# Graph attention and expert layers: pairs and single items in the edge loop

**Trace summary.** The page is one execution under the profiler, slowest core; times in us unless marked ns, Lnnn a source line. Parts: engine busy times, 40 slices in busy tenths (PEclk is TensorE's granted clock), DMA queues, the critical chain, the costliest instruction groups (busy, mean ns, idle before and its releaser), DMA issues. The chain is left out here.

```text
span 5757.8 us, 71899 instructions
## 1 busy us (share of the span) xinstructions
PE 3226.4 (56%) x12879; PEld 2360.6 (41%) x12880; DVE 2900.7 (50%) x7388; ACT 1672.6 (29%) x3669; POOL 3447.8 (60%) x3727
## 2 busy tenths in 40 slices
PE   5555555555555555554445555555555555547994
PEld 4434343444444444443333343433333333335672
DVE  6545554555555555555445554555555555553344
ACT  4222222222222222222223333333333333321222
POOL 5666666666666666665666666666666666635422
PEclk7776776766777766676777767767777677768997
DMA  5444444444444444444444444444444444453324
GB/s 152 119 116 117 116 116 115 117 116 116 116 116 116 116 116 116 116 111 106 118 120 121 121 124 119 121 121 121 121 121 121 121 121 121 121 152 116 98 82 160
DMA packets 327512, 686.29 MB, mean 119 GB/s; under 512 B 78480, under 2 KB 154392, under 8 KB 327165
## 3 DMA queue, kind: packets, MB, share of 16 engines
q0 software_dynamic: 175456, 482.08, 32.2%
q1 hardware_dynamic: 151401, 203.05, 12.4%
q10 hardware_dynamic: 596, 0.53, 0.0%
HBM read 618.23 MB, written 75.11 MB: 120 GB/s over the span
## 5 line engine op out<-in xcount | busy, mean ns | idle before, releaser
L1084 POOL DMA_INDIRECT rows<-table,idx x3296 | 3126.5, 949 | 1808.4 <-issue 968.6
L1233 PE MATMUL bank<-rows,hit 128*128 128x260 f32 (+1 forms) x6656 | 2335.6, 512 | 1492.2 <-DVE acc L1343 816.9
L1233 PEld LDWEIGHTS bank<-rows,hit 128*128 128x128 f32 x6656 | 1624.0, 257 | 1968.3 <-DVE acc L1343 844.3
L1343 DVE TENSOR_TENSOR acc<-acc,bank 128x260 f32 (+1 forms) x1664 | 699.2, 420 | 1274.3 <-remote 665.0
L1116 ACT ACTIVATE arg<-arg 128x32 f32<-128x32 f32 (+1 forms) x416 | 91.1, 219 | 3308.3 <-DVE arg L1323 2429.8
L1330 DVE TENSOR_TENSOR rows<-rows,bank 128x1024 f32<-128x1024 f32 x832 | 974.8, 1213 | 54.2 <-ACT rows L1119 32.8
L1220 PE MATMUL bank<-du,hit_t 128*128 x3328 | 318.9, 181 | 837.7 <-DVE bank L1308 750.0
L1294 DVE TENSOR_TENSOR hit<-bank,dst_loc 128x256 f32<-128x256 f32 x1664 | 696.0, 419 | 89.6 <-issue 83.1
L1220 PEld LDWEIGHTS bank<-du,hit_t 128*128 128x128 bf16 x3328 | 255.1, 102 | 1024.9 <-issue 940.2
L1308 DVE TENSOR_REDUCE bank<-bank 128x64 f32<-128x192 f32 (+1 forms) x416 | 118.8, 286 | 921.0 <-remote 784.1
L1110 ACT ACTIVATE hit_t<-gap,ones 128x1024 bf16<-128x1024 bf16 x416 | 477.6, 1148 | 45.0 <-issue 0.8
(11 more groups left out here) (256 smaller groups left out, 2124.4 us busy)
## 6 DMA issues: line engine op xcount, KB each, us to landing
loc<-loc_row SPq DMA_DIRECT2D x416, 256.0 KB
rows<-table,idx POOLq DMA_INDIRECT x3296
sent<-zeros SPq DMA_DIRECT2D x208, 66.3 KB
xe<-sent SPq DMA_DIRECT2D x106, 128.5 KB
got<-back SPq DMA_DIRECT2D x96, 128.0 KB, 3.5
fw<-in_L_ffn_W SPq DMA_DIRECT2D x16, 512.0 KB, 9.0
table<-acc POOLq DMA_DIRECT2D x49, 130.0 KB
table<-acc SPq DMA_DIRECT2D x49, 128.5 KB
```

The lines of the kernel that those rows point to most:

```text
L1084: pool.indirect_dma_start(rows[:, way, n, 0:R], None, table, bass.IndirectOffsetOnAxis(idx[:, way, n:n + 1], 0)).then_inc(rows_in[way], 16)
L1233: last = nc.tensor.matmul(sum_bank[m][:, 0:R], hit[:, way, n, :], rows[:, way, n, 0:R], start=(n == m * PAIR), stop=(n == (m + 1) * PAIR - 1))
L1343: nc.vector.tensor_tensor(kp.acc[:, t, 0:R], kp.acc[:, t, 0:R], sum_bank[m][:, 0:R], ALU.add).then_inc(added, 1)
```

**Timings so far.**

- time, median of 3: 5763.14 us (5763.11 to 5764.21)
- the profiled execution: time, span: 5759.51 us, 5757.8 us
- busy: GpSimd, TensorE, VectorE, ScalarE: 3447.8, 3226.4, 2900.7, 1672.6 us
- DMA packets, bytes: 327512, 686.29 MB
- mean granted TensorE clock: 0.721 of full speed

**Reference program.**

```python
def gat(x, src, dst, W, a_src, a_dst, b, heads, concat):   # N = 6250 nodes, 256 features
    h = (x @ W).reshape(n, heads, -1)
    al_s, al_d = einsum('nhf,hf->nh', h, a_src), einsum('nhf,hf->nh', h, a_dst)
    e = leaky_relu(al_s[src] + al_d[dst], 0.2)              # 200000 edges sorted by dst
    ex = exp(e - segment_max(e, dst)[dst])
    alpha = ex / (segment_sum(ex, dst)[dst] + 1e-16)
    out = segment_sum(h[src] * alpha[:, :, None], dst)      # the scatter by destination
    return (out.reshape(n, -1) if concat else out.mean(1)) + b

x = x + gat(elu(gat(layernorm(x), 4 heads)), 1 head)        # every node also has an edge to itself
# then 8 experts of 256 -> 512 -> 256 on layernorm(x), the best 2 of each node, weighted by softmax
x = x + sum over the two of weight * (gelu(z @ w1 + b1) @ w2 + b2)
```

**Change tried.** A step now has six items that form three pairs and two items that are summed singly: five sums in four banks taken in turn, five additions. Each tile's items are divided by the plan into pairs and singles so that no empty items are needed within the tiles: 1616 items, 202 steps a layer. SyncE broadcasts the destination places of two steps in one transfer into a buffer that holds two times two steps, and clears the rows of `sent` for two steps in one transfer. The work of a finished tile rides three turns later instead of four, and one more tile is finished behind the loop. The two expert results of a node are stored in adjacent rows of `back` and read back in one transfer.

```diff
-PAIRS = (WINDOWS + NT - 1 + NT) // 2
-STEPS = -(-2 * PAIRS // (SETS * ST)) * SETS
+STEPS = -(-(WINDOWS + NT - 1) // (2 * ST)) * 2
+PAIRED = 6
+UNITS = ((0, 1), (2, 3), (4, 5), (6,), (7,))
+HALVES = ((0, 1), (2, 3, 4))
...
+                def pair_items():
+                    dve.wait_ge(excess_spread, 1)
+                    done.then_wait(tt(under[:, :], less[:, 0, :], kp.bank[4][0:NT, 128:128 + NT], ALU.mult))
+                    done.then_wait(nc.vector.tensor_reduce(least[:, 0:1], under[:, :], AX.X, ALU.min))
...
-    HALF = ST // PAIR // 2
-    LAG = 4
+    SUMS = len(UNITS)
+    LAG = 3
...
-        loc = b.sb(f"loc_{layer}", [P, 2, ST * P], BF16)
+        loc = b.sb(f"loc_{layer}", [P, 2, 2, ST * P], BF16)
...
-                def load(s, way, turn):
-                    if not early(s):
-                        sp.wait_ge(gap_ready, s - 1)
-                    step_rows = kp.loc_row[bass.ds(s * ST, ST), :]
-                    sp.dma_start(loc[:, way, :], step_rows.rearrange("i w -> (i w)").unsqueeze(0).to_broadcast(
-                        [P, ST * P])).then_inc(loc_in[way], 16)
-                    if clear is not None:
-                        sp.dma_start(clear[bass.ds(s * CLEAR, CLEAR), :], zeros[0:CLEAR, :]).then_inc(sent_zeroed, 16)
+                def load_loc(s, way):
+                    if not number(s) or s >= SETS:
+                        sp.wait_ge(gap_ready, s - 2)
+                    two_steps = kp.loc_row[bass.ds(s * ST, 2 * ST), :]
+                    sp.dma_start(loc[:, way // 2, :, :].rearrange("p a e -> p (a e)"),
+                                  two_steps.rearrange("i w -> (i w)").unsqueeze(0).to_broadcast([P, 2 * ST * P])
+                                  ).then_inc(loc_in[way // 2], 16)
+
+                def clear_rows(s):
+                    sp.dma_start(clear[bass.ds(s * CLEAR, 2 * CLEAR), :].rearrange("(a p) f -> p a f", a=2),
+                                 zeros[0:CLEAR, :].unsqueeze(1).to_broadcast([CLEAR, 2, D + 1])
+                                 ).then_inc(sent_zeroed, 16)
...
                 def sum_rows(s, way, half):
                     pe.wait_ge(scaled, s * PIECES + half + 1)
-                    for m in range(half * HALF, (half + 1) * HALF):
-                        if not number(s) or s >= 1:
-                            pe.wait_ge(added, (s - 1) * 2 * HALF + m + 1)
-                        for n in range(m * PAIR, (m + 1) * PAIR):
-                            last = nc.tensor.matmul(sum_bank[m][:, 0:R], hit[:, way, n, :], rows[:, way, n, 0:R],
-                                                    start=(n == m * PAIR), stop=(n == (m + 1) * PAIR - 1))
+                    for m in HALVES[half]:
+                        if not number(s) or s * SUMS + m >= 4:
+                            pe.wait_ge(added, s * SUMS + m - 3)
+                        for n in UNITS[m]:
+                            last = nc.tensor.matmul(sum_bank[(way + m) % 4][:, 0:R], hit[:, way, n, :], rows[:, way, n, 0:R],
+                                                    start=(n == UNITS[m][0]), stop=(n == UNITS[m][-1]))
                     last.then_inc(summed, 1)
...
                     if far:
                         make_hit(s + 2, later, 3)
+                    if follows:
+                        add_sum(s - 1, way - 1, 4, tiles)
                     if ahead:
                         for piece in range(PIECES):
                             scale_rows(s + 1, nxt, piece)
...
-                    for a in range(2):
-                        sp.dma_start(got[0:few(t), j, a, :], kp.back[bass.ds((t + a * NT + SLOT_TILES) * P, few(t)), :]).then_inc(got_in[j], 16)
+                    sp.dma_start(got[0:few(t), j, :, :],
+                                 kp.back[bass.ds((2 * t + SLOT_TILES) * P, 2 * few(t)), :].rearrange(
+                                     "(p a) d -> p a d", a=2)).then_inc(got_in[j], 16)
```

More of the change, by code:

```diff
@@ L51 @@
 BIG = 1.0e30
-ROUND = float(1 << 23)
+ROUND = float(3 << 22)
 SLOT_TILES = (2 * N + EXPERTS * (P - 1)) // P
@@ L224, in start_phase @@
         low = b.sb("low", [P, NT + 1], F32)
-        item = b.sb("item", [P, BLOCKS], F32)
+        single = b.sb("single_item", [P, 1], F32)
+        single_2 = b.sb("single_item_of_two", [P, ST - PAIRED], F32)
         below = b.sb("below", [rows, NT + 1, SPLIT], F32)
@@ L230, in start_phase @@
         length = b.sb("length", [NT, NT + 1], F32)
-        even = b.sb("even_length", [NT, NT + 1], F32)
+        half = b.sb("half_length", [NT, NT + 1], F32)
         key = b.sb("key", [NT, NT + 1], F32)
[L233 to L236, removed]
+        less = b.sb("less", [NT, 3, NT], F32)
+        rank = b.sb("rank", [NT, 1], F32)
+        items_to = b.sb("items_to", [NT, 2], F32)
+        most = b.sb("most_pairs_to", [NT, 2], F32)
+        allowed = b.sb("allowed_pairs", [NT, 1], F32)
+        excess = b.sb("excess", [NT, 1], F32)
+        excess_diag = b.sb("excess_diag", [NT, NT], F32)
+        under = b.sb("excess_under", [NT, NT], F32)
+        least = b.sb("least_excess", [NT, 2], F32)
+        paired = b.sb("paired_to", [NT, 2], F32)
+        single_to = b.sb("single_to", [NT, 2], F32)
+        place_of = b.sb("low_and_offsets", [NT + 1, 3], F32)
         tile_id = b.sb("tile_id", [NT, 1], F32)
         by_rank = b.sb("tile_by_rank", [NT, NT], F32)
-        item_row = b.sb("item_row", [NT, BLOCKS * P], F32)
         past = b.sb("item_past", [NT, BLOCKS * P], F32)
-        within = b.sb("item_within", [NT, BLOCKS * P], F32)
+        within = b.sb("item_within", [NT + 1, BLOCKS * P], F32)
         tile_f = b.sb("tile_f", [P, BLOCKS], F32)
@@ L282, in start_phase @@
         items_placed = b.sem("items_placed")
+        place_set = b.sem("place_columns_set")
+        excess_ready = b.sem("excess_ready")
+        excess_spread = b.sem("excess_spread")
         within_ready = b.sem("within_ready")
@@ L324, in _ @@
                                allow_small_or_imprecise_dtypes=True).then_inc(const_done, 1)
-                nc.gpsimd.iota(item[:, :], [[P, BLOCKS]], base=0, channel_multiplier=1,
-                               allow_small_or_imprecise_dtypes=True).then_inc(const_done, 1)
+                nc.gpsimd.iota(by_step(within, NT + 1)[:, :, 0:PAIRED], [[PAIRED, BLOCKS * P // ST], [1, PAIRED]], base=0,
+                               channel_multiplier=0, allow_small_or_imprecise_dtypes=True).then_inc(const_done, 1)
+                nc.gpsimd.iota(by_step(within, NT + 1)[:, :, PAIRED:ST], [[ST - PAIRED, BLOCKS * P // ST], [1, ST - PAIRED]],
+                               base=0, channel_multiplier=0, allow_small_or_imprecise_dtypes=True).then_inc(const_done, 1)
                 nc.gpsimd.iota(low_key[:, 0:NT], [[P, NT]], base=0, channel_multiplier=0,
@@ L495, in rank_tiles @@
                                                                   ALU.mult, ALU.add))
-                    done.then_wait(ts(even[:, :], length[:, :], 0.5, 0.25, ALU.mult, ALU.add))
-                    done.then_wait(nc.vector.tensor_single_scalar(even[:, :], even[:, :], ROUND, ALU.add))
-                    done.then_wait(ts(even[:, :], even[:, :], -ROUND, 2.0, ALU.add, ALU.mult))
+                    done.then_wait(ts(half[:, :], length[:, :], 0.5, -0.25, ALU.mult, ALU.add))
+                    done.then_wait(nc.vector.tensor_single_scalar(half[:, :], half[:, :], ROUND, ALU.add))
@@ L499, in rank_tiles @@
+                    done.then_wait(nc.vector.tensor_single_scalar(half[:, :], half[:, :], -ROUND, ALU.add))
                     done.then_wait(ts(less[:, 0, :], key[:, 0:NT], key[:, NT:NT + 1], None, ALU.is_lt))
-                    done.then_wait(tt(less[:, 1, :], less[:, 0, :], even[:, 0:NT], ALU.mult))
-                    done.then_wait(nc.vector.tensor_reduce(rank[:, :], less[:, :, :], AX.X, ALU.add))
-                    done.then_wait(tt(end[:, :], rank[:, 1:2], even[:, NT:NT + 1], ALU.add))
@@ L503, in rank_tiles @@
-                    tt(place_of[:, 1:2], start[:, NT:NT + 1], rank[:, 1:2], ALU.subtract).then_inc(within_ready, 1)
+                    tt(less[:, 1, :], less[:, 0, :], length[:, 0:NT], ALU.mult)
+                    done.then_wait(tt(less[:, 2, :], less[:, 0, :], half[:, 0:NT], ALU.mult))
+                    nc.vector.tensor_reduce(rank[:, :], less[:, 0, :], AX.X, ALU.add)
+                    nc.vector.tensor_reduce(items_to[:, 0:1], less[:, 1, :], AX.X, ALU.add)
+                    done.then_wait(nc.vector.tensor_reduce(most[:, 0:1], less[:, 2, :], AX.X, ALU.add))
@@ new lines, in rank_tiles @@
+                    tt(items_to[:, 1:2], items_to[:, 0:1], length[:, NT:NT + 1], ALU.add)
+                    done.then_wait(tt(most[:, 1:2], most[:, 0:1], half[:, NT:NT + 1], ALU.add))
+                    done.then_wait(ts(allowed[:, :], items_to[:, 1:2], PAIRED / 2.0 / ST, 0.5 / ST - 0.5, ALU.mult, ALU.add))
+                    done.then_wait(nc.vector.tensor_single_scalar(allowed[:, :], allowed[:, :], ROUND, ALU.add))
```

(89 more changed lines are left out.)

19 lines of the change are left out of this document (9 added, 10 removed).

**Estimate beforehand.** GpSimd was taken to set the pace of the two edge layers, 12.0 us a step of 8 items. 5763 - 144 + 12 = 5631 us, a little less for fewer transfers: 5625 us, range 5530 to 5690.

**Effect.** About level: a run takes 0.3% more time than it did.

The changed kernel takes 5781.70 us (median of 13 runs, 5772.43 to 5783.97) against 5763.14 us (5757.66 to 5767.31): a ratio of 1.003, with a 95% interval of 1.0022 to 1.0039. It is slower by 19 us, where 138 us less were forecast.

The account below looks back on a forecast made before the run.

Parts of the forecast that it names:

- The gain of the removed steps: Both edge layers: 208 steps a layer become 202, so 12 steps at 12.0 us, 144 us, leave the path.
- The step of the prediction that failed: VectorE in the edge loops: of 170 us for 404 fifth additions, only 5 to 10% lengthens the time, 10 to 15 us.
- The rival named in the prediction: Edge loops: all 0.42 us and tighter bank reuse lengthen every step, 170 against 144 us, about 5790 us; slower 0.12.
- Transfers of two steps: SyncE's broadcasts: half as many may shorten the common stops; counted as nothing, yet a little taken off, 5631 to 5625 us.
- The small terms: Outside the steps: tiles left behind each loop and longer plan cost some 5 us; last phase's joined reads return about that.

**Why the prediction was wrong, and which parts of it held.**

**The gain of the removed steps was right, and under-sized.** The forecast took 12 steps of 12.0 us off the path, 144 us. With the two single items summed as a pair again (wrong where they belong to different tiles), so that the fifth sum and addition are gone, 202 steps a layer took 5571.3 us against 5763.1 us before, 191 us less. In the traces 180 us of it are in the two loops: 144 by their number, 36 because a step was 11.86 us instead of 11.95 us long. 18 us come behind the last gather, and the head is 4 us longer.

**The main cause of the outcome is that five sums go round four banks.** The fifth sum of a step can begin only when the first sum of the same step has been added, and the second sum only after the third addition of the step before, which itself has to wait for that step's fifth sum. With four sums, each waited only for the addition of its own number in the step before. Now TensorE hands the first half to VectorE, waits for the addition, makes the fifth sum, and hands over again; GpSimd may refill the rows only after that. Over 4000 us of the two loops TensorE's waits for additions grew from 687 to 1525 us, most of them at the second sum (947 us) and the fifth (574 us), and GpSimd's waits for sums from 49 to 425 us. With both waits taken away, by writing the fifth sum beside the fourth in one bank and leaving out a few of its columns, the ratio to the kernel before fell from 1.003 to 0.977, about 150 us (the second ratio is from another chip). With a fifth bank, set against a kernel that has the weights in SBUF as it has, the gain was 87 us (5570.4 against 5657.8 us). No run took away one of the two waits alone.

**The step of the prediction that failed** is the one that let only 5 to 10% of the added 170 us of VectorE's work through, 10 to 15 us, because VectorE is busy for half of the time and GpSimd seldom waited for sums. The five-sum arrangement as a whole cost 210 us in its place (5781.7 against 5571.3 us), about 150 us of it, by the ratios, through the banks. The step was read off the waits of a kernel in which no sum waited for an addition of its own step. The change used that slack up, and the old row (GpSimd's waits for sums, 8.4 us in 500) could not say what the wait would be without it. Lateness was visible: in the same 500 us VectorE stood for up to 13.1 us for what the profile called "remote", and the forecast left that word unread. Where single events were followed, these were rises of TensorE's semaphore, ten and in one place fifteen microseconds behind the recorded ends of its products. With the second hand-over in each step VectorE's waits of this kind went from 165 to 270 in 4000 us, and with the fifth sum beside the fourth they were 142. The late rises are not paid in full at each hand-over: the 150 us are 0.37 us for each of the 404 steps. That the lateness is what makes the tighter banks dear is likely from this and not shown.

**The rival named in the prediction came out in its time** (5790 us forecast, 5781.7 us measured), in part by luck: it set 170 us against 144 us, and the runs have 210 us against 191 us. Its weight was on the wrong part, too: it priced 404 additions of 0.42 us at 170 us and put the tighter use of the banks in brackets. The runs put about 150 us on the banks. What is left between the kernel with the fifth sum beside the fourth and the one with four sums is about 58 us, the most that the fifth addition can cost there. With five banks and the weights in SBUF the fifth addition is no longer seen in the time (5570.4 us against 5571.3 us with four sums and the weights in PSUM), though the moved weights, worth about 27 us in the kernel before, may hide some of it.

**Transfers of two steps** were said to count for nothing, with a hope in the low end of the range, and then took 6 us off the sum (5631 to 5625 us). With transfers of one step the changed kernel took 5792.7 us instead of 5781.7 us, so they gave some 10 us, at the edge of what is measured. They did not do away with the long stops: between 400 and 2400 us VectorE's longest wait put down to "remote" is 12.2 us in the changed kernel, 12.3 us with transfers of one step, and 12.8 us in the kernel before.

**The small terms** were of the right size: some 5 us for the longer plan and the tiles left behind, and as much back from the joined reads. By the traces the head grew by 3.5 us, and the time behind the last gather fell by 3.8 us.

What stays open: why TensorE's semaphore rises so late in both kernels, how the 150 us divide between the fifth sum's wait and the second sum's, why moving the weights helps, and how much of the 58 us is the fifth addition and how much the bank that two sums share.

**What to carry to other kernels.**

When work is divided more finely over the same ring of buffers, count how far back each wait reaches before and after: a fifth item in a ring of four turns a wait on the last step into a wait within this one and moves every other wait one item closer, and the idle time that the engines showed before says nothing about its price. If a profile puts long waits down to nothing it can name, compare when the semaphore rose with the recorded end of the instruction that raises it, and take a delay there as a warning that an added hand-over may cost more than the instruction it adds. What it does cost only a run tells: ten microseconds at single hand-overs came to 0.37 us a step here. A control run that changes only the side condition is worth its time: here moving the weights alone took 124 of the 211 us that the fifth bank seemed to give.

**What the runs showed of the hardware that was not expected.**

- The semaphore raised by a TensorE product rose ten microseconds and more after the product's recorded end (recorded 3012.04 us, raised 3022.14 us; in the kernel before, two halves recorded at 2993.01 and 2997.13 us were raised at 3008.08 and 3008.26 us), and the engines that wait for it moved with the semaphore, not with the recorded end. Whether the products ran late or only their report did can't be told from these traces.
- Sequencer operations of VectorE that take 0.04 to 0.06 us at other times take 0.70 us in stretches: about 799 of them between 300 and 5000 us in the kernel before, 80 in the changed one, 550 with four sums, 96 with transfers of one step. Their number does not go with the time of the kernel, nor with the number of transfers.
- Reading the weights (8 x 4 columns) from SBUF instead of PSUM in the scaling of the rows lengthened GpSimd's gathers (0.949 to 1.013 us in the kernel before, 0.945 to 1.020 us in the changed one) and still made the kernel before 0.5% and the changed one 2.1% quicker. Which instruction gained was not isolated: the scaling itself did not (1.21 us in PSUM, 1.22 us in SBUF).
